# First context turned by TensorE, second x statistics on ScalarE, output weights folded in step one, and identity products while the weights load

### What is the reference?

```python
def attention(x, context, Wq, Wkv, Wout, b_out, g):   # x already layer-normed
    q = jnp.einsum('oc,bcn->bon', Wq, x)
    k, v = jnp.split(jnp.einsum('oc,bcn->bon', Wkv, context), 2, axis=1)
    q = softmax(split_heads(q), axis=-2) * 64 ** -0.5
    k, v = softmax(split_heads(k), axis=-1), split_heads(v)
    ctx = jnp.einsum('bhdn,bhen->bhde', k, v)
    out = jnp.einsum('bhde,bhdn->bhen', ctx, q).reshape(b, 512, n)
    out = jnp.einsum('oc,bcn->bon', Wout, out) + b_out[None, :, None]
    return (out - mean(out, 1)) * jax.lax.rsqrt(var(out, 1) + 1e-05) * g

def gated(x, A, B, Wr):                               # x already layer-normed
    vals, idx = jax.lax.top_k(x @ Wr.T, 16)
    G = scatter(softmax(vals), idx)                   # 64 experts of rank 16
    h = jnp.einsum('nd,krd->nkr', x, A)
    return jnp.einsum('nkr,kdr->nd', h * G[:, :, None], B) * 2.0

x = x + attention(layernorm(x), ctx_4096, ...)
x = x + gated(layernorm(x), A, B, Wr)
```

### What does the change do?

Four things are done. `keep_busy` multiplies the identity by itself 8 times before the weights are turned and 2 times after. The context of sequence 0 is turned by eight TensorE transposes into the accumulator's PSUM pair and copied out by ScalarE, in place of sixteen small DMA loads and a VectorE transpose. The mean and variance of the second x are made by two ScalarE passes with an accumulator, in step -1, in place of `bn_stats` and `bn_aggr` on VectorE in step 0. `fold_weights` moves from step 1 to step 0, with the scaled z copied to SBUF and rounded by ScalarE, and the low part subtracted by GpSimd. The first x is also loaded in two halves, each with its own semaphore.

```diff
-                if not edge or 0 <= s + 1 < BATCHES:
+                if not edge or 1 <= s + 1 < BATCHES:
                     load_blocks(s + 1, 1 - par)
...
-            load_x(0, 0)
+            sp.dma_start(x_sb[:, 0, 0:BANK], x[0][:, 0:BANK]).then_inc(half_loaded, 16)
+            sp.dma_start(x_sb[:, 0, BANK:N], x[0][:, BANK:N]).then_inc(x_loaded[0], 16)
...
+            def folded_weights_lo():
+                pool.wait_ge(z_hi_ready, 1)
+                pool.tensor_tensor(z_lo[:, :], z_all, z_hi[:, :].bitcast(F32), ALU.subtract).then_inc(z_lo_ready, 1)
...
                     context_lo(1, 1)
+                    folded_weights_lo()
+                    norm_queries(0, 0, 2)
                     context_turned_lo(0)
-                    norm_queries(0, 0, 2)
...
+            def folded_weights():
+
+                act.wait_ge(z_folded, 1)
+                act.activation(z_all, z_sum, ACT.Copy, bias=0.0, scale=DH ** -0.5).then_inc(z_copied, 1)
+                act.wait_ge(z_copied, 1)
+                act.copy(z_hi[:, :], z_all).then_inc(z_hi_ready, 1)
+
+            def second_stats():
+
+                act.wait_ge(x_loaded[1], 16)
+                act.activation(scratch[0], x_sb[:, 1, :], ACT.Identity, bias=0.0, scale=1.0,
+                               accum_out=x_sum[:, :]).then_inc(x_mean_ready, 1)
+                act.wait_ge(x_mean_ready, 2)
+                act.activation(neg_mean[:, :], x_sum[:, :], ACT.Copy, bias=0.0, scale=-1.0 / N).then_inc(neg_mean_ready, 1)
+                act.wait_ge(neg_mean_ready, 2)
+                act.activation(scratch[1], x_sb[:, 1, :], ACT.Square, bias=neg_mean[:, 0:1], scale=1.0,
+                               accum_out=x_squares[:, :]).then_inc(x_squared, 1)
+                act.wait_ge(x_squared, 1)
+                act.activation(veps[:, :], x_squares[:, :], ACT.Copy, bias=EPS, scale=1.0 / N).then_inc(veps_ready, 1)
+
...
                 exp_queries(0, 0, 0)
-                negate_mean(1)
+                act.wait_ge(first_turned, 1)
+                act.copy(cT[:, :], acc_flat).then_inc(c_turned, 1)
                 shift_x(1)
                 norm_x(1, 1)
                 x_hi(1, 1)
                 exp_queries(0, 0, 1)
                 exp_keys(0, 0, 0)
                 exp_keys(0, 0, 1)
+                projection()
+                context_hi(1, 1)
                 exp_queries(0, 0, 2)
-                context_hi(1, 1)
-                projection()
                 exp_keys(0, 0, 2)
+                folded_weights()
+                exp_queries(0, 0, 3)
                 context_turned_hi(0)
-                exp_queries(0, 0, 3)
                 exp_keys(0, 0, 3)
...
                     context_hi(0, 0)
+                    second_stats()
                     return
...
-                if edge and s == 1:
-                    act.wait_ge(z_folded, 1)
-                    act.activation(z_hi[:, :], z_sum, ACT.Copy, bias=0.0, scale=DH ** -0.5).then_inc(z_hi_ready, 1)
...
                 weights()
-                stats_x(1, 1, 0)
                 max_queries(0, 0)
                 shift_queries(0, 0, 0)
-                stats_x(1, 1, 1)
-                mean_x(1)
...
-                turn_context(0, 0)
...
-                if edge and s == 1:
-                    dve.wait_ge(z_hi_ready, 1)
-                    dve.scalar_tensor_tensor(out=z_lo[:, :], in0=z_sum, scalar=DH ** -0.5, in1=z_hi[:, :].bitcast(F32),
-                                             op0=ALU.mult, op1=ALU.subtract).then_inc(z_lo_ready, 1)
...
+            def keep_busy(count):
+                for _ in range(count):
+                    pe.matmul(warm, ident[:, :], ident[:, :], start=True, stop=True)
+
             def turn_weights():
                 pe.wait_ge(ident_ready, 1)
+                keep_busy(8)
...
                     last.then_inc(qk_turned, 1)
+                keep_busy(2)
                 pe.wait_ge(qk_lo_ready, 1)
 
+            def turn_first_context():
+
+                pe.wait_ge(ctx_loaded[0], 16)
+                for m in range(NCH):
+                    last = pe.transpose(acc_flat[:, m * P:(m + 1) * P], ctx_sb[0][:, m * P:(m + 1) * P], ident[:, :])
+                last.then_inc(first_turned, 1)
+
             def centre_projection():
 
                 pe.wait_ge(centre_ready, 1)
+                pe.wait_ge(c_turned, 1)
...
                 queries(0, 0, 0, True)
+                turn_first_context()
                 queries(0, 0, 1, True)
...
                 queries(0, 0, 3, True)
+                fold_weights()
                 keys(0, 0, 3, True)
...
-                if edge and s == 1:
-                    fold_weights()
```

More of the change, by code:

```diff
@@ L200, in xattn_ffn @@
         half_normed, half_hi_ready, half_lo_ready = sem("half_normed"), sem("half_hi_ready"), sem("half_lo_ready")
-        z_folded, z_hi_ready, z_lo_ready = sem("z_folded"), sem("z_hi_ready"), sem("z_lo_ready")
+        z_folded, z_copied, z_hi_ready, z_lo_ready = sem("z_folded"), sem("z_copied"), sem("z_hi_ready"), sem("z_lo_ready")
+        half_loaded, first_turned, x_squared = sem("half_loaded"), sem("first_turned"), sem("x_squared")
+        z_all = o_sb[:, 0, :]
+        x_sum, x_squares = sb("x_sum", [P, 1]), sb("x_squares", [P, 1])
+        scratch = [kT[:, i].rearrange("p n c -> p (n c)") for i in range(2)]
+        warm = ps[:, 1, 0, 0:P]
         ctx_loaded = [sem(f"ctx_loaded{i}") for i in range(2)]
@@ L1052, in stats_x @@
             def stats_x(b, p, h):
-                if h == 0:
+                if isinstance(b, int) and b == 0:
+                    dve.wait_ge(*((half_loaded, 16) if h == 0 else (x_loaded[0], 16)))
+                elif h == 0:
                     dve.wait_ge(x_loaded[p], 8 * (b - p) + 16)
@@ L1088, in turn_context @@
             def turn_context(b, p):
-                dve.wait_ge(blk_loaded[p], 16 * 8 * (b - p) + 256)
+                dve.wait_ge(blk_loaded[p], 16 * 8 * (b - p) + 256 * p)
                 wait_for(dve, cT_lo_ready, b)
@@ L1538, in add_weighted @@
                     if isinstance(b, int) and b == 0:
-                        pe.wait_ge(z_lo_ready, 1)
+                        pe.wait_ge(z_copied, 1)
                     pe.wait_ge(cT_lo_ready, b + 1)
@@ L1550, in fold @@
                 wait_slot(pe, "M0", s, edge)
+                if edge and s == 1:
+                    pe.wait_ge(z_lo_ready, 1)
                 for j in range(CH):
```

### What did one profiled run look like?

One profiled execution on the slowest core, in us unless ns is written; L12 is line 12 of the kernel. 1 busy time (PEld: TensorE's weight loads), 2 busy tenths in 40 slices (PEclk: granted clock), 3 DMA queues, 4 the chain that ended last, 5 costly groups with the idle time before them and its releaser, 6 DMA issues.

```text
span 1807.0 us, 29294 instructions
## 1 busy us (share of the span) xinstructions
PE 1771.6 (98%) x9586; PEld 1530.4 (85%) x9586; DVE 1481.3 (82%) x2076; ACT 1077.6 (60%) x1368; POOL 1186.5 (66%) x549
## 2 busy tenths in 40 slices
PE   7999999999999999999999889999999999999998
PEld 5888888888888888888888788999999999999987
DVE  8999999999999999999999886777777777777751
ACT  6898988889898888989889742222222222222210
POOL 5787887878787787878778727555555555555531
PEclk9999999999999999999999999999999999999999
DMA  5232323233232323223233454444444444444441
GB/s 134 62 76 69 80 65 83 61 67 77 63 78 66 82 62 74 73 60 77 67 70 99 139 177 154 164 157 155 157 159 153 162 163 163 158 159 159 156 135 47
DMA packets 289869, 197.00 MB, mean 109 GB/s; under 512 B 214496, under 2 KB 255968, under 8 KB 289824
## 3 DMA queue, kind: packets, MB, share of 16 engines
q1 hardware_dynamic: 280784, 189.60, 36.2%
q10 hardware_dynamic: 9040, 6.82, 1.3%
HBM read 130.29 MB, written 70.25 MB: 111 GB/s over the span
## 4 chain that ended last, share of the span: by engine, by line
PE 82%; DVE 7%; issue 5%; POOL 3%; ACT 3%; ACTq 0%; DMA 0%; DVEq 0%; POOLq 0%
PE ps L52 25%; PE ps L54 23%; PE ps L53 23%; PE ps L1515 6%; PE ps L1505 5%; DVE k_min L1050 2%; DVE t_lo L1077 1%; POOL rstd_c L563 1%; ACT t_hi L723 1%; ACT ek L691 1%; POOL o_blk L569 1%; POOL hT_lo L578 1%; DVE w_ra_lo L1095 0%; POOL xT_lo L573 0%; DVE x L1208 0%
## 5 line engine op out<-in xcount | busy, mean ns | idle before, releaser
L548 POOL TENSOR_TENSOR eq<-eq,q_inv 128x1024 f32<-128x1024 f32 x128 | 243.1, 1910 | 159.8 <-DVE q_inv L1046 159.8
L552 POOL TENSOR_TENSOR kT_lo<-kT,kT_hi 128x1024 fp32r<-128x1024 f32 x128 | 306.1, 2404 | 22.0 <-ACT kT_hi L673 22.0
L573 POOL TENSOR_TENSOR xT_lo<-work,xT_hi 128x1024 fp32r<-128x1024 f32 x31 | 74.1, 2391 | 289.8 <-ACT xT_hi L783 289.8
L52 PE MATMUL ps<-w_ra_hi,xT_hi 128*128 128x384 f32 (+1 forms) x768 | 250.8, 327 | 2.7 <-DVE xT_lo L1151 1.5
L54 PE MATMUL ps<-w_ra_hi,xT_lo 128*128 128x384 f32 (+1 forms) x768 | 250.2, 326 | 0.0
L53 PE MATMUL ps<-w_ra_lo,xT_hi 128*128 128x384 f32 (+1 forms) x768 | 250.2, 326 | 0.0
L52 PE MATMUL ps<-w_b_hi,hT_hi 128*128 128x512 f32 x496 | 196.0, 395 | 0.0
L54 PE MATMUL ps<-w_b_hi,hT_lo 128*128 128x512 f32 x496 | 194.1, 391 | 0.0
L53 PE MATMUL ps<-w_b_lo,hT_hi 128*128 128x512 f32 x496 | 193.6, 390 | 0.0
L563 POOL TENSOR_TENSOR rstd_c<-var_c,minus_half 128x32 f32<-128x32 f32 x32 | 173.5, 5421 | 10.0 <-DVE var_c L1121 10.0
L1021 DVE SCALAR_TENSOR_TENSOR ql<-ps,k_inv,qh 128x1024 fp32r<-128x1024 f32 x128 | 160.9, 1257 | 18.0 <-ACT qh L680 18.0
(11 more groups left out here) (162 smaller groups left out, 4748.5 us busy)
## 6 DMA issues: line engine op xcount, KB each, us to landing
x_sb<-in_x SPq DMA_DIRECT2D x64, 512.0 KB, 4.5
ctx_sb<-in_ctx SPq DMA_DIRECT2D x32, 512.0 KB, 3.6
ctx_blk<-in_ctx SPq DMA_DIRECT2D x512, 32.0 KB, 2.3
attention_out<-o_sb SPq DMA_DIRECT2D x32, 512.0 KB, 2.7
o_sb<-attention_out SPq DMA_DIRECT2D x32, 512.0 KB, 4.6
x_turn<-x_blk SPq DMA_DIRECT2D x31, 512.0 KB, 2.6
work<-x_turn SPq DMA_DIRECT2D x124, 128.0 KB, 2.8
h_turn<-h_blk SPq DMA_DIRECT2D x31, 512.0 KB, 3.4
```

Source lines behind the costliest of these rows:

```text
L52: pe.matmul(out, stat_hi, mov_hi, start=first, stop=False)
L548: pool.tensor_tensor(v, v, per_row(q_inv[:, i, :], 2 * HEADS, DH), ALU.mult).then_inc(q_normed, 1)
L552: pool.tensor_tensor(kT_lo[:, i % 2, :, :], kT[:, i % 2, :, :], kT_hi[:, i % 2, :, :].bitcast(F32), ALU.subtract).then_inc(kT_lo_ready, 1)
```

### How long did it take before?

| | |
|---|---|
| median of 3 runs | 1809.6 us (1809.05 to 1810.23) |
| profiled execution | 1808.81 us, span 1807.0 us |
| TensorE (PE) busy | 1771.6 us, 98% of the span |
| VectorE (DVE) busy | 1481.3 us, 82% |
| GpSimd (POOL) busy | 1186.5 us, 66% |
| ScalarE (ACT) busy | 1077.6 us, 60% |
| TensorE's granted clock, whole run | 0.998 |

### What was predicted before the run?

The prediction took TensorE to be busy without a gap after the first 45 us, with ScalarE's order bounding the first step. A shorter start was to gain 0.7 to 2.8 us, likeliest 2.4, giving 1807.2 us (1805.0 to 1809.3).

### Did it help?

The kernel needs nearly the same time, 0.16% less.

The changed kernel took 1806.25 us (median of 16 runs, 1804.67 to 1809.17) against 1809.28 us of the kernel before (16 runs, 1808.30 to 1810.52): 3.0 us less, a ratio of 0.9984 with a 95% interval of 0.9978 to 0.9990. In us that is a gain of 1.8 to 4.0. The profiled execution has a span of 1804.3 us against 1807.0.

The account below looks back on a forecast made before the run.

Parts of the forecast that it names:

- the likeliest term: Whole kernel, through a shorter start: a gain of 2.4 us, or 0.13%, within 0.7 to 2.8 us.
- From there on TensorE is busy without a gap: After the first 45 us: TensorE never idles, so the gain made by then stays and no later stage adds any.
- The gain at the start: First 45 us: the shorter start was to give 0.7 to 2.8 us, likeliest 2.4 us.
- The load of x in halves: Start: the first statistics, about 0.7 us, overlap the load of x, which saves some 0.6 us.
- The wait for the weights: Start: TensorE's first wait, 5.2 us, is for the weights and stays.
- The first queries: Start: at the faster pace their six products take 1.4 in place of 2.6 us; they stand about 2 us earlier.
- The first key exponential: Start: it frees the pair for the third queries and comes about 1.2 us earlier.
- The last key exponential of step 0: Starts step 1; ended at 34.5 us before, put at 31.8 if the faster pace holds, 33.9 if it falls back.
- ScalarE's order bounds the step: Step 0: second statistics hold ScalarE to near 13.2 us, context copy adds 1 us, normed x ends near 17.9.
- The forecast's way to the other side: Passes over z and GpSimd's subtraction delay step 1 by 1 us, giving 1810.6 us; slower by over 0.2%: chance 0.04.
- GpSimd "takes nothing more": Start: with 2.4 us more for z's low part, GpSimd is done about when the turned keys want it.

### Why was the prediction right or wrong?

The kernel got 3.0 us faster, from 1809.28 to 1806.25 us, and two causes carry it. The first is at the start: the identity products bring TensorE to 0.23 us a product before the first queries, so the first queries end at 10.65 in place of 12.24 us, and once the pipeline is filled, at 127 us, the changed kernel leads by 1.45 us: the same instruction stands that much earlier. With the identity products alone taken out of the change that lead is 0.12 us, and the kernel took 1807.04 us. The medians by themselves, 0.8 us apart, do not settle this; the products' starts and the first key exponential, at 18.76 with and 20.12 us without them, do. The second is at the end: in the last 105 us the lead grows by 1.7 us, because the longer TensorE program moves a 16 KB load of instructions off a store that TensorE's next work waits for. The store takes 2.6 us to land in place of 4.4, and a wait of 1 us behind it is gone, worth 1.23 us with the products just after it; a smaller wait behind an earlier store gives the other 0.44. Forty TensorE instructions that only count up a semaphore, added to the kernel before, gave the same 1.7 us at the end, though they made the start 2.2 us later. The kernel before with the identity products alone, whose start stayed as it was, gave 1.7 us at the end as well and took 1806.71 us; the kernel before, run once more, gave none.

The two together are 3.15 us by the traces; half a microsecond of the lead goes between 127 and 1702 us. Each figure is from one trace of a kernel, and two traces of the kernel before stood 0.6 us apart at 127 us. The forecast was 1807.2 us, with 1805.0 to 1809.3 around it. The time lies in it, but not by the sum that was given: the start gave less than the likeliest term, and a gain that the sum did not have made up for it. That the two nearly cancel is luck.

- **"From there on TensorE is busy without a gap, so what it gains by then stays, and no later stage can add to it."** This step failed. In 100 to 1000 us of the kernel before TensorE waits 1.3 us in all, but in 1000 to 1100 us, where the attention part ends and the gated layer begins, some 10 us, and near the end 1.1 us for a turned x. With the products just behind it, what TensorE waited for the turned x near the end was worth 1.7 us, more than the start gave. The busy share of 98% hid it. What showed it afterwards was the lead at two marks far apart, 1.45 us at 127 us and 2.7 us at the end.
- **The gain at the start, forecast as 0.7 to 2.8, likeliest 2.4 us.** It measured 1.45; the mechanism was right and the size was off. The load of x in halves was put at 0.6 us and gave 0.13: the first product began at 9.19 in place of 9.32 us, since the second half lands later than the whole did (its statistics begin at 4.66; the whole tile's began at 4.21). The wait for the weights, put down as unchanged, ended 0.5 us later (5.74 in place of 5.22). The first queries, put at 2 us earlier, ended 1.6 us earlier. The first key exponential came 1.25 us earlier, as forecast (1.2).
- **The last key exponential of step 0 "at about 31.8 if the faster pace holds and at 33.9 if it falls back".** It ended at 32.84 us, between the two: the pace held for the first queries and fell for the third ones. After 2.5 us of waiting for ScalarE the products of the third queries took 0.43 us, and the granted clock in 20 to 25 us was 0.66, so a good part of that stretch ran at 1.2 GHz in place of 2.4. TensorE, fed earlier, then waited 2.6 us in place of 1.7 at the start of step 1, and fell again: 0.73 in 35 to 40 us, where the kernel before has 1.00. Gained time turned into a longer wait, and the wait cost pace.
- **ScalarE's order bounds the step.** This held for the changed kernel, whose ScalarE had no idle time from the second statistics to the high part of the second x at 17.9 us, as forecast. But TensorE was as close a bound: without the identity products ScalarE waited 1.2 us for the first shifted queries. Later in the step ScalarE's order shows which part of the change did harm: with the fold of the output weights put back into step 1 the last key exponential began at 31.01 us in place of 31.64, TensorE waited 1.9 us in place of 2.6, the granted clock stayed at 1.00 in 35 to 40 us, and the lead at 127 us was 2.30 us. The kernel took 1805.30 us. The forecast's way to the other side, that the passes over z delay step 1, was thus real, but its 0.85 us are less than the 1.3 us that the identity products give at the same mark.
- **GpSimd "takes nothing more".** Nearly: the turned keys' high part was there at 36.18 us and GpSimd began on it at 36.43, a quarter of a microsecond late.

The Trainium skill, page "TensorE: Matmul & The Clock Gate", section "What's actually happening", has the rule behind the first cause: "the default state is throttled, and activity releases the throttle." The trace agrees, with 0.43 us a product before and 0.23 after. That the identity products are not enough by themselves is shown by the kernel before with nothing but them: there 2.36 us of idle lay between them and the first queries, the products took 0.43 us, and the first key exponential stayed at 20.09 us.

The Trainium skill, page "Runtime: NRT & Kernel Launch", section "Instruction fetch mechanics", says that an engine's program is loaded in blocks of 16 KiB, by a DMA queue of its own, while it runs, and that the crossing of a block's border is mostly hidden. The trace agrees on the block, a packet of 0.02 MB about every 24 us, and no wait of TensorE begins with it. But it is not hidden from the store: with the load on it the store took 4.4 and 4.5 us in two traces of the kernel before, 3.8 us with sixteen more TensorE records, which move the load only part of the way, and 2.6 us in the five traces where the load ran ahead of it. In three of these the next load met the next store, which then took 3.2 us (the changed kernel), 3.8 us (the kernel before with the identity products alone) and 4.0 us (with the forty counting instructions) in place of 2.6; TensorE did not wait for that one.

The 1.8 us by which the store is late are longer than the load's 0.96 us because the store's last pieces come only after it: in the kernel before all but four of its packets had started by 1734.7 us, and these four follow one by one from 1735.5 us, where the load ends. That they wait for the same one of the 16 DMA engines is read from these times; the view does not name the engine.

What stays open is the half microsecond of lead that goes in the middle of the run. By TensorE's products some 0.8 us goes in small steps up to 1030 us, where the second trace of the kernel before also falls 0.6 us behind the first; some 0.75 us comes back near 1032 us, where only the first trace of the kernel before has a stretch at half pace; and some 0.4 us goes near 1076 us.

### What carries over to other kernels?

Compare a change at two marks, one just behind it and one near the end, before its gain is put down to it: here only half of the gain was made where the change acts, and the other half came from where the program's instructions happen to be loaded. Throw-away products in TensorE's idle time paid here when the real ones followed after 1.32 us and did nothing when they followed after 2.36 us, and a wait opened behind them can give the pace back. A pass moved forward into an engine that bounds the step is not free, even when it leaves a later step: here it cost 0.85 us.

### What was not expected of the hardware?

- Adding instructions to TensorE's program at the start, even forty that compute nothing, changed the time of a store 1,730 us later, from 4.4 to 2.6 us, and with the forty the next store took 4.0 in place of 2.6.
- A counting instruction on TensorE took about 0.15 us, an estimate from forty of them that held it from 1.6 to 7.7 us.
- The granted clock's column shows 1.00 in the first 15 us of the kernel before, while its products took 0.43 us there; the pace had to be read from the products' starts.
- Two traces of one kernel had TensorE at half pace at different places (in 20 to 25 us a granted clock of 0.69 and 0.53, in 1030 to 1040 us 0.83 in the first trace only), which moved marks by 0.6 us: more than some terms of the sum.
